# First head's stacks loaded during the projections, merged last block of gate and up, and projection transposes one step later

### What is the reference?

```python
xn = _layernorm(x)
# first layer: attention branch with its own gated MLP
q, k, v = split(xn @ Wqkv + bqkv);  qp, kp = elu(q) + 1, elu(k) + 1
attn = (qp @ (kp.T @ v)) / (qp @ kp.sum(1) + 1e-6)
h = layer_norm(xn + attn, g1, b1)
ffn = (silu(h @ Wg + bg) * (h @ Wu + bu)) @ Wd + bd
attn_branch = layer_norm(h + ffn, g2, b2)
fp4_branch = fp4_linear(silu(fp4_linear(xn, w_gate)) * fp4_linear(xn, w_up), w_down)
x = x + attn_branch + fp4_branch
# second layer
xn = _layernorm(x)
q, k, v = heads(xn @ W_qkv + b_qkv);  q, k = rmsnorm(q, qn_w), rmsnorm(k, kn_w)
attn = softmax(q @ k.T * D ** -0.5) @ v @ W_proj + b_proj
light = gelu(rms(xn, gamma_l) @ w1_l.T + b1_l) @ w2_l.T + b2_l
heavy = the same with w1_h, w2_h for the 256 tokens of each sequence picked by coordinate descent on xn @ routing_token
x = x + attn + light + heavy
```

### What was edited?

In the mix, the last 42 columns of gate and of up lie in one tile of 106 columns (up begins at column 64), and one pair of matmuls makes both; ScalarE copies the up part without its bias, which VectorE adds as it multiplies. In the projections, turning and all that follows it move by one lag, the normalising stays where it was, and the ring of `x` plus biases has six tiles where it had eight. The tiles of the first head's stacks, `q0` and `k0`, are there from the projections on: SyncE loads their parts after the fourth of eight groups, and their constant rows are set at the start of the projections. The attention loads the two shift rows and the second head's stacks ahead of its loop, waits for constants by head, and copies the values ahead of the top score.

```diff
@@ phase_mix
-                    for j, wt in enumerate((T["wg"], T["wu"])):
+                    if r0 == WHOLE:
                         for ch in range(CC):
-                            last = pe.matmul(b[j][0:rows, :], wt[:, ch, r0:r0 + rows], x1T[:, ch, :], start=ch == 0, stop=ch == CC - 1)
+                            last = pe.matmul(b[0][0:UP_AT + LAST, :], T["wgu"][:, ch, :], x1T[:, ch, :], start=ch == 0, stop=ch == CC - 1)
+                    else:
+                        for j, wt in enumerate((T["wg"], T["wu"])):
+                            for ch in range(CC):
+                                last = pe.matmul(b[j][0:rows, :], wt[:, ch, r0:r0 + rows], x1T[:, ch, :], start=ch == 0, stop=ch == CC - 1)
...
+                    if rows == LAST:
+                        act.copy(tu[0:rows, n % 2, :], pair[pk][0][UP_AT:UP_AT + rows, :]).then_inc(S[f"pair_free{pk}"].sem, 1)
...
+                if rows == LAST:
+                    dve.scalar_tensor_tensor(hT[0:rows, n, :], tu[0:rows, n % 2, :], T["bu"][0:rows, n:n + 1], th[0:rows, n % 2, :], ALU.add, ALU.mult).then_inc(S["hT_ready"].sem, 1)
@@ phase_project
-    LAST_LAG = 17
+    LAST_LAG = 18
+    XB_RING = 6
...
+            def load_stacks():
+                for stack, which, parts_ in ((T["q0"], 0, Q_STACK), (T["k0"], 1, K_STACK)):
+                    for r, part in enumerate(parts_):
+                        sp.dma_start(stack[r * D:(r + 1) * D, :], T["qkT"][0, which, part, 0:D, :]).then_inc(T["stacks_loaded0"], 16)
...
             for g in range(NG):
+                if g == NG // 2:
+                    for k in range(2):
+                        sp.wait_ge(parts_out[k], NG // 4 * PART_BYTES)
+                    load_stacks()
...
-                for f, lag in ((turn_parts, 15), (light, 14), (turn_hidden, 12), (turn, 4), (project, 6)):
+                for f, lag in ((turn_parts, 16), (light, 15), (turn_hidden, 13), (turn, 5), (project, 7)):
...
-                for f, lag in ((copy_turn, 5), (square, 8), (copy_parts, 16), (copy_hidden, 13), (keep_v, 7), (high, 13)):
+                for f, lag in ((copy_turn, 6), (square, 9), (copy_parts, 17), (copy_hidden, 14), (keep_v, 8), (high, 14)):
...
-                for f, lag in ((weigh, 13), (bias, 10), (lowest, 14)):
+                for f, lag in ((weigh, 14), (bias, 11), (lowest, 15)):
...
+            dve.memset(T["k0"][SHIFT_ROW:STACK, :], 1.0).then_inc(o.sem, o.one())
...
-                for f, lag in ((bias, 7), (hidden, 7), (rest, 14), (mean_square, 8), (stats, 0)):
+                for f, lag in ((bias, 8), (hidden, 8), (rest, 15), (mean_square, 9), (stats, 0)):
...
-                for f, lag in ((normalise, 4), (score, 5), (add_light, 14)):
+                for f, lag in ((normalise, 4), (score, 5), (add_light, 15)):
...
-                if 0 <= step - 12 < NT:
-                    norm(step - 12)
+                if 0 <= step - 13 < NT:
+                    norm(step - 13)
@@ phase_attend
-            with sp.Fori(0, TURNS_) as i:
+            for h in range(2):
+                sp.dma_start(qs[h][SHIFT_ROW:STACK, :], T["shift"][0, h, :, :]).then_inc(loaded[h], 16)
+            for stack, which, parts_ in ((qs[1], 0, Q_STACK), (ks[1], 1, K_STACK)):
+                for r, part_ in enumerate(parts_):
+                    sp.dma_start(stack[r * D:(r + 1) * D, :], T["qkT"][0, which, part_, D:2 * D, :]).then_inc(loaded[1], 16)
+            with sp.Fori(1, TURNS_) as i:
...
-            pe.wait_ge(setup, NSET)
...
+                        pe.wait_ge(setup, NSET[1]) if h else None
...
-            top_score()
             values(0, 0)
             values(0, 1)
+            dve.memset(ks[1][SHIFT_ROW:STACK, :], 1.0).then_inc(setup, 1)
+            top_score()
             shift_scores()
```

More of the change, by code:

```diff
@@ L226, in _ @@
             by_rows(T["wqkv"][:, :, 0:C], w["Wqkv"][:, 0:C], C, loaded)
-            by_rows(T["wg"], w["Wg"], C, loaded)
+            by_rows(T["wg"], w["Wg"][:, 0:WHOLE], C, loaded)
             load_x(6)
-            by_rows(T["wu"], w["Wu"], C, loaded)
+            by_rows(T["wu"], w["Wu"][:, 0:WHOLE], C, loaded)
+            by_rows(T["wgu"][:, :, 0:LAST], w["Wg"][:, WHOLE:WHOLE + LAST], C, loaded)
+            by_rows(T["wgu"][:, :, LAST:UP_AT + LAST], w["Wu"][:, WHOLE + LAST - UP_AT:WHOLE + LAST], C, loaded)
             by_rows(T["wd"], w["Wd"], T["HG"], loaded)
@@ L235, in _ @@
             by_rows(T["wproj"], w["W_proj"], C, loaded)
-            sp.wait_ge(loaded, 16 * (7 + len(T["rows"]) - 1))
+            sp.wait_ge(loaded, 16 * (9 + len(T["rows"]) - 1))
         @blk.tensor
@@ L422, in _ @@
             keep_sums(1)
+WHOLE, LAST, UP_AT = 640, 42, 64
 MIX_HEAD = [("TX", 0), ("TX", 1), ("XQ", 0), ("Q", 0), ("Q", 1), ("F", 0), ("F", 1), ("XQ", 1), ("N", 0), ("N", 1), ("HT", 0)]
@@ L455, in phase_mix @@
     HALF = HF // 2
+    assert HG == WHOLE + LAST
     GB, FB = blocks_of(HG), blocks_of(HF)
@@ L654, in step @@
                                    bias=T["bg"][0:rows, n:n + 1])
-                    act.activation(tu[0:rows, n % 2, :], pair[pk][1][0:rows, :], ACT.Identity,
-                                   bias=T["bu"][0:rows, n:n + 1]).then_inc(S[f"pair_free{pk}"].sem, 1)
+                    if rows == LAST:
+                        act.copy(tu[0:rows, n % 2, :], pair[pk][0][UP_AT:UP_AT + rows, :]).then_inc(S[f"pair_free{pk}"].sem, 1)
+                    else:
+                        act.activation(tu[0:rows, n % 2, :], pair[pk][1][0:rows, :], ACT.Identity,
+                                       bias=T["bu"][0:rows, n:n + 1]).then_inc(S[f"pair_free{pk}"].sem, 1)
             for kind, n in MIX_HEAD:
@@ L791, in gate_g @@
                 dve.wait_ge(S["out_ready"].sem, S["out_ready"].before(i, OUT_USE["D", GROUP - 1] + 1))
-                dve.tensor_tensor(hT[0:rows, n, :], tu[0:rows, n % 2, :], th[0:rows, n % 2, :], ALU.mult).then_inc(S["hT_ready"].sem, 1)
+                if rows == LAST:
+                    dve.scalar_tensor_tensor(hT[0:rows, n, :], tu[0:rows, n % 2, :], T["bu"][0:rows, n:n + 1], th[0:rows, n % 2, :], ALU.add, ALU.mult).then_inc(S["hT_ready"].sem, 1)
+                else:
+                    dve.tensor_tensor(hT[0:rows, n, :], tu[0:rows, n % 2, :], th[0:rows, n % 2, :], ALU.mult).then_inc(S["hT_ready"].sem, 1)
             def add_f(i, t):
@@ L877 @@
 QK_PARTS = 3
+PART_BYTES = 2 * QK_PARTS * 16
 SAFE_SCORE = 60.0
@@ L898, in phase_project @@
         zb, gl, gT = sb("zb", [P, RING, P]), sb("gl", [P, RING, P]), sb("gT", [P, G, P])
-        xb, junk = sb("xb", [P, RING, C]), sb("junk", [P, 2, C])
+        xb, junk = sb("xb", [P, XB_RING, C]), sb("junk", [P, 2, C])
         st, mv = sb("st", [P, RING, 6]), sb("mv", [P, RING, 2])
@@ L903, in phase_project @@
         prod, wrow, brow, bvb = sb("prod", [P, D]), sb("wrow", [P, C]), sb("brow", [P, C]), sb("bvb", [P, CC, P])
-        identb, zeros, bound = sb("identb", [P, P], BF16), sb("zeros", [QK_PARTS * NH2, S_], BF16), sb("bound", [P, 1])
+        identb, zeros, bound = sb("identb", [P, P], BF16), sb("zeros", [QK_PARTS * NH2, N4], BF16), sb("bound", [P, 1])
         tpx = c.enter_context(nc.psum_tensor("p_tpx", [P, 4, P], F32))
@@ L918, in phase_project @@
         blk = c.enter_context(nc.Block())
-        PART_BYTES = 2 * QK_PARTS * 16
         xn_rows, x_rows = (T[n].rearrange("(n p) c -> n p c", p=P) for n in ("xn_rows", "x_rows"))
@@ L933, in _ @@
             sp.wait_ge(zero_set, 1)
-            sp.dma_start(T["shift"].rearrange("b h k n -> (b h k) n"), zeros[:, :]).then_inc(zero_stored, 16)
+            for at in range(0, S_, N4):
+                sp.dma_start(T["shift"].rearrange("b h k n -> (b h k) n")[:, at:at + N4], zeros[:, :]).then_inc(zero_stored, 16)
             def store_xn(g):
@@ L959, in _ @@
                 store_parts(g)
-            sp.wait_ge(zero_stored, 16)
+            sp.wait_ge(zero_stored, S_ // N4 * 16)
             sp.wait_ge(x_out, NG * 16)
@@ L1066, in _ @@
             for step in range(NT + LAST_LAG):
-                if step % G == 0 and 0 <= (step - 12) // G < NG:
-                    root((step - 12) // G)
-                    gelu((step - 12) // G)
-                for f, lag in ((copy_turn, 5), (square, 8), (copy_parts, 16), (copy_hidden, 13), (keep_v, 7), (high, 13)):
+                if step % G == 1 and 0 <= (step - 13) // G < NG:
+                    root((step - 13) // G)
+                    gelu((step - 13) // G)
+                for f, lag in ((copy_turn, 6), (square, 9), (copy_parts, 17), (copy_hidden, 14), (keep_v, 8), (high, 14)):
                     if 0 <= step - lag < NT:
@@ L1088, in bias @@
             def bias(t):
-                after(pool, x_added, t - RING + 1)
-                pool.tensor_tensor(xb[:, t % RING, :], T["x"][:, t, :], brow[:, :], ALU.add).then_inc(x_biased, 1)
+                after(pool, x_added, t - XB_RING + 1)
+                pool.tensor_tensor(xb[:, t % XB_RING, :], T["x"][:, t, :], brow[:, :], ALU.add).then_inc(x_biased, 1)
```

(27 more changed lines are left out.)

### What did one profiled run look like?

One profiled execution on the slowest core, in us unless ns is written; L12 is line 12 of the kernel. 1 busy time (PEld: TensorE's weight loads), 2 busy tenths in 40 slices (PEclk: granted clock), 3 DMA queues, 4 the chain that ended last, 5 costly groups with the idle time before them and its releaser, 6 DMA issues. The chain is left out here.

```text
span 2158.6 us, 31747 instructions
## 1 busy us (share of the span) xinstructions
PE 1987.6 (92%) x10127; PEld 845.3 (39%) x10127; DVE 934.0 (43%) x2376; ACT 1399.8 (65%) x1944; POOL 284.9 (13%) x321
## 2 busy tenths in 40 slices
PE   6879999999999976777699999999999999999998
PEld 3545655655655643444122222222222222222237
DVE  7857878878878845776113331240000000000003
ACT  2433333333333313667699999999999999999962
POOL 1002303303303312444100000001000000000000
PEclk9989999999999989999799999999999999999999
DMA  9000000000000000233311011011011011001005
GB/s 271 1 0 1 1 0 0 0 0 0 0 0 0 0 8 20 91 115 101 96 31 31 16 31 30 16 31 49 17 30 30 15 30 30 18 26 30 15 1 166
DMA packets 59482, 72.56 MB, mean 34 GB/s; under 512 B 12830, under 2 KB 50888, under 8 KB 59400
## 3 DMA queue, kind: packets, MB, share of 16 engines
q1 hardware_dynamic: 54728, 69.91, 10.6%
q0 software_dynamic: 576, 1.57, 0.2%
q10 hardware_dynamic: 4096, 0.02, 0.1%
HBM read 45.38 MB, written 26.08 MB: 33 GB/s over the span
## 5 line engine op out<-in xcount | busy, mean ns | idle before, releaser
L1467 ACT ACTIVATE s_e<-s_sc 128x1024 f32<-128x1024 f32 (+1 forms) x1056 | 979.7, 1003 | 51.9 <-PE s_sc L1498 44.5
L1498 PE MATMUL s_sc<-s_q,s_k 99*128 99x512 bf16 x2048 | 535.8, 383 | 20.2 <-DMA s_q<-softmax_shift 18.4
L1510 PE MATMUL s_ob<-s_e,s_v 128*32 128x512 f32 x4096 | 545.6, 605 | 0.1
L1498 PEld LDWEIGHTS s_sc<-s_q,s_k 99*128 99x128 bf16 x2048 | 158.3, 98 | 527.0 <-ACT s_e L1467 390.2
L1622 DVE COPY s_o<-s_ob 128x512 f32<-128x512 f32 x32 | 22.1, 692 | 672.1 <-PE s_ob L1510 672.1
L1510 PEld LDWEIGHTS s_ob<-s_e,s_v 128*32 128x32 f32 x4096 | 80.8, 108 | 217.7 <-ACT s_e L1467 130.4
L653 ACT ACTIVATE m_th<-m_mm,t_bg 128x512 f32<-128x512 f32 (+1 forms) x48 | 33.0, 687 | 144.0 <-PE m_mm L577 144.0
L643 ACT ACTIVATE m_tf<-m_mm 128x352 f32<-128x352 f32 x64 | 29.6, 463 | 128.0 <-PE m_mm L544 127.9
L568 PE MATMUL m_out<-t_wdq,m_hqT 128*128 128x256 f32 (+1 forms) x384 | 94.4, 388 | 1.1 <-ACT m_hqT L600 1.1
L583 PE MATMUL m_out<-t_wd,m_hT 128*128 128x256 f32 (+1 forms) x384 | 94.5, 389 | 0.0
L544 PE MATMUL m_mm<-t_wgq,m_xqT 128*128 128x352 f32 x256 | 90.3, 476 | 3.9 <-DVEq L769 3.9
(11 more groups left out here) (298 smaller groups left out, 2492.2 us busy)
## 6 DMA issues: line engine op xcount, KB each, us to landing
qk_parts<-p_partsT SPq DMA_DIRECT2D x48, 256.0 KB, 3.0
s_q<-qk_parts SPq DMA_DIRECT2D x192, 64.0 KB
s_k<-qk_parts SPq DMA_DIRECT2D x192, 64.0 KB
t_x<-in_L_attn_x SPq DMA_DIRECT2D x8, 512.0 KB, 9.9
xn_rows<-p_xn SPq DMA_DIRECT2D x8, 512.0 KB, 2.9
x_rows<-t_x SPq DMA_DIRECT2D x8, 512.0 KB, 2.9
t_v<-x_rows SPq DMA_DIRECT2D x8, 512.0 KB, 7.5
out<-t_v SPq DMA_DIRECT2D x16, 256.0 KB, 2.3
```

The costliest lines, as they stand in the source:

```text
L1467: act.activation(ex_of(s)[:, 0:n], sc[s % BANKS_][:, 0:n], ACT.Exp, scale=D ** -0.5).then_inc(S["exp_done"].sem, 1)
L1498: last = pe.matmul(sc[s % BANKS_][:, j * 512:(j + 1) * 512], ks[h][:, kt * P:(kt + 1) * P], qs[h][:, qc * 512:(qc + 1) * 512], start=True, ...
L1510: last = pe.matmul(ob[h][32 * qc:32 * qc + 32, :], vh[h][:, kt, :], ex_of(s)[:, j * 512:(j + 1) * 512], start=kt == 0, stop=kt == KT - 1)
```

### What were the times without the change?

| | before |
|---|---|
| time, median of 3 (lowest to highest) | 2160.57 us (2158.55 to 2162.98) |
| the profiled execution: its own time / span of the trace | 2160.37 us / 2158.6 us |
| PE busy | 1987.6 us, 92% |
| ACT busy | 1399.8 us, 65% |
| DVE busy | 934.0 us, 43% |
| POOL busy | 284.9 us, 13% |
| mean granted clock of TensorE | 0.978 |

### What was predicted before the run?

Three stages in turn set the end: PE nearly full in the mix, PE and DVE waiting for each other in the projections, PE waiting for DMA at the attention's start. 12 + 13 + 6 = 31 us gives 2129 us, range 2113 to 2145.

### Did it help?

| | before | after |
|---|---|---|
| time, median (lowest to highest) | 2160.38 us (2158.55 to 2162.98) | 2121.1 us (2118.85 to 2123.53) |
| the profiled execution: its own time / span | 2160.37 us / 2158.6 us | 2123.53 us / 2121.8 us |
| mean granted clock of TensorE | 0.978 | 0.976 |

What follows compares the result with a forecast made beforehand.

Steps and rivals of the forecast that it cites:

- Projections: Second layer's projections: turning one step later wins about half of PE's 30.0 us wait, 16 us, less 3 us: 13 us.
- the next limit: Projections: once PE's wait on normalised rows leaves the loop, DVE (VectorE) itself limits, so only about half, 16 us, is won.
- additional step at the end: Projections: turning one step later adds a step at the end, costing 3 us.
- Mix: First layer's gated MLP: merging the last gate and up block saves 1.88 us in eight turns, 15 us at most, counted 12.
- 0.4 us was forecast: Mix: with 1.4 us of slack against 1.88 us saved, PE would wait about 0.4 us for the next rounded rows.
- the 3 us allowed for: Mix: 15 us at most from the merged runs, counted as 12 us since PE then waits for rounded rows.
- Attention: Start of the attention loop: stack loads already done and shift row first let the first matmul start 6.6 us earlier, counted 6.
- The way to the slower side: DVE paces both stages, no gain there; loads and additional step cost 12 us against 6: about 2166 us, slower 0.03.

### Why was the prediction right, and where a step of it was wrong?

The forecast was 2129 us, 31 us less than before; 2121.1 us were measured, 39.3 us less. The main cause is the order of work in the second layer's projections. In these, every engine walks through steps, and a task's lag is the step at which it takes up a tile. Before, PE turned a tile in the very step in which VectorE normalised it, so PE waited for VectorE, and VectorE in turn for PE's product, tile after tile. Moving PE's transposes and all that follows by one step, alone, took 23.5 us off (ratio 0.9893, 0.9876 to 0.9909); merging the last gate and up block alone took 10.7 us, loading the first head's stacks (its queries and keys, as the scores read them) early alone took 3.5 us. Together these are 37.7 us, so nearly all of the 39.3 us (interval 35.6 to 43.0 us) is accounted for by the three parts.

**Projections: forecast 13 us, measured 23. This is the step that failed.** The forecast said that PE's wait on the normalised rows goes, that VectorE then is the next limit, that so about half of the wait is won (16 of 30.0 us), and that an additional step at the end costs 3 us. The first of these came true. Three things behind it were wrong.

- The wait was taken from a window of 150 us, 30.0 us. Over all products of queries and keys it was 43.5 us.
- The additional step costs nothing: behind the last product the stage took 30.6 us before and 30.5 us with the lags moved alone, and ahead of the first product 22.4 and 22.5 us.
- The next limit is not VectorE. Adding 16.7 us of work to VectorE lengthened the stretch by only 6.4 us. Taking the square root away from ScalarE, and with it the two loads of function tables (1.28 us each) in each group of four tiles, shortened it by 21 us, from 165.6 to 144.6 us, with VectorE's work all there. PE's waits on ScalarE, nearly all for its copies, fell by 13.2 us in that run, and PE's own time for the same matmuls by 8.8 us, at a granted clock of 0.99 where it was 0.92. So PE itself (4.5 us for a tile, without a wait, in three of four) and ScalarE's table loads set the pace. VectorE comes close behind them: with the loads gone it was busy 78.9 of the 80 us from 846 to 926 us.

By these numbers the sum comes out: 43.5 us of PE's waits go, 19.8 us come back as waits on ScalarE (17.9 and 1.9 us), which leaves 23.7 us; PE's own work took 1.1 us longer, and the stretch fell by 22.8 us. So about half of the wait was indeed won, but by luck: the half that stayed was ScalarE's and not VectorE's.

The loads of ScalarE are read from this row, which stands for one of two in each group of four tiles:

```profile
936.78 1.28 ACT L1066 ACT_TABLE_LOAD   x1
```

The page "ScalarE: Activation LUTs" of the Trainium skill, section "Table sets: the hidden batching unit", has as its rule to batch activations by table set, since square root and Gelu lie in different sets and copies and identity in every one. The trace agrees: with the identity in place of the square root, one load of the sixteen was left.

**Mix: forecast 12 us, measured 10.7 us alone.** The mechanism was right. One run of four matmuls goes from each of eight turns, and PE now reaches the next rounded rows before VectorE has them: it waited for them once before and eight times with the merged block, 0.31 us in the turn looked at where 0.4 us was forecast. The size was a little off: in the mix PE was busy 604.7 us with the merged block alone and 618.1 us before, so the eight runs were worth 13.4 us, not 15 us. PE's idle time there grew by 2.6 us, from 38.1 to 40.7 us, near the 3 us allowed for.

**Attention: forecast 6 us, measured 3.5 us alone (interval 1.3 to 5.6 us).** With the whole change the gap in front of the first scores fell by 7.1 us, by the mechanism foreseen: the stacks are there, the shift row goes first, and the first matmul starts 1.80 us after its issue. What the forecast left out is that the attention itself then took 2.4 us longer. 0.9 us of it lies in the first head, where the granted clock in the second four us of scores was 0.80 and before the change 1.00. About 1.5 us lies behind ScalarE's logarithm, at the end of the fifth turn: with the early loads alone the granted clock there fell to 0.50 after PE had stood idle for 1.57 us, and with the merged block alone it stayed at 1.00 after an idle time of the same length. In all four kernels with the early loads the attention took 1029.6 to 1029.7 us, in the three without them 1027.2 to 1027.4 us. Why the clock falls there in one kernel and not in the other stays open; it was not tried.

**The way to the slower side** (VectorE paces both stages, and the loads hold up the stores) did not come. With the early loads alone the projections took 189.2 us against 188.4 us.

### What carries over to other kernels?

Where two engines work through steps with fixed lags, look for a wait on something that another engine makes in the same step: it can bind both engines into one loop. Here one step of lag took it out, 23.5 us, at no cost at either end of the stage and without a longer ring of buffers. Sum such a wait over the whole stage. To find what remains, look for the long waits at regular places and for the engine that ends them, and do not go by busy shares alone: here VectorE was busy 80% of the stretch and hid 10 of 16.7 us of added work, and ScalarE, busy 67%, held PE up once in four tiles.

### What did the runs show of the hardware?

A table load of ScalarE took 1.28 us, and the activation behind it started 1.30 us after the load began, 0.02 us after it ended. The page "ScalarE: Activation LUTs" of the Trainium skill, section "What ACT_TABLE_LOAD costs", puts a whole switch at 2.66 us, with a drain of 1.38 us besides the load of 1.28 us. The load agrees; of the drain nothing is to be seen between load and activation here, and ScalarE's cast ahead of the load ended 0.02 us before it began, so the switch cost 1.3 us here.

A stall of PE can be followed by a low clock, and need not be. In the changed kernel's projections PE waited 3.05 us for ScalarE's copies up to 896.54 us, and from 896 to 902 us the granted clock was 0.50 (1.2 GHz, the lower of its two levels); it waited 3.05 us up to 920.56 us too, and from 918 to 926 us the clock was 1.00. Without the square root, where no wait of PE in the stretch was over 1.1 us, it was 1.00 from 826 us to the stretch's end at 950.6 us.

The granted clock moves single stretches by some us: the products of queries and keys took 188.4 us at 0.97 before the change and 185.5 us at 0.98 with the merged block alone, which leaves that stage as it was. So a difference of 3 us in one stage of one profile is not yet an effect.
